# 64-wide attention: another order of value products, turns, scores and the reciprocal copy within a head pair

## The diff under test

On TensorE, the value products come ahead of the second head's turns, the last score step of the pair behind the first two fills of these turns, and the third fill ahead of the next pair's first scores. VectorE takes the value products out ahead of the last maxima. ScalarE does the last exps ahead of the copy of the reciprocals. GpSimd's spreading waits until TensorE has read the reciprocals of the pair before, and VectorE's reciprocal waits until GpSimd has spread those of the pair before.

```diff
-        def spread(p):
+        def spread(p, first=False):
             pool.wait_ge(inverted, p + 1)
+            if not first:
+                pool.wait_ge(t_ready, 7 * p)
...
             if k >= 1:
-                spread(PAIRS * b + k - 1)
+                spread(PAIRS * b + k - 1, first=(k == 1))
...
                 turn(p - 1, k - 1, 0, (2,))
-            scores(p, k, 2)
             if k == MIXED:
                 at, bank = ring_mix(b, 1)
                 mix2(at, bank, at - 1)
+            if k >= 2:
+                sums(p - 2, k - 2, *ring_sums(b, k, last))
             if k:
                 turn(p - 1, k - 1, 1, (0, 1))
-            if k >= 2:
-                sums(p - 2, k - 2, *ring_sums(b, k, last))
+            scores(p, k, 2)
+            if k:
+                turn(p - 1, k - 1, 1, (2,))
             if last < 2:
                 scores(p + 1, k + 1, 0)
             if k:
-                turn(p - 1, k - 1, 1, (2,))
                 spread_rec(p - 1, k - 1)
...
             if k:
                 copy_turned(p - 1, k - 1, 1)
+            exps(p, k, 2)
+            if k:
                 copy_rec(p - 1, k - 1)
-            exps(p, k, 2)
...
-        def invert(p, k):
+        def invert(p, k, first=False):
             dve.wait_ge(exped, 2 + 3 * (p + 1))
+            if not first:
+                dve.wait_ge(rec_spread, p)
             dve.reciprocal(rec[:], total[:, k % 2, :, :]).then_inc(inverted, 1)
...
             if k:
-                invert(p - 1, k - 1)
+                invert(p - 1, k - 1, first=(k == 1))
...
                 take_part(b, k, 1)
-            tops(p, k, 2)
             if k == MIXED:
                 copy_y(b, *ring_mix(b, 1))
             if k >= 2:
                 take_out(p - 2, k - 2, *ring_sums(b, k, last))
+            tops(p, k, 2)
             if last < 2:
                 tops(p + 1, k + 1, 0)
```

## What the kernel has to compute

```python
qkv = x @ W_qkv
q, k, v = split into 16 heads of 64
q, k = (apply_rope(q), apply_rope(k))
dots = jnp.einsum('bhid,bhjd->bhij', q, k) * scale
dots = jnp.where(causal, neg, dots)
attn = jax.nn.softmax(dots, axis=-1)
out = jnp.einsum('bhij,bhjd->bhid', attn, v)
out = jax.nn.relu(out @ W_o1) @ W_o2          # then a layer norm
```

## Where the time went without the edit

| | |
|---|---|
| median of 3 runs | 1458.83 us (1457.54 to 1460.3) |
| the profiled execution | 1457.85 us, span 1456.1 us |
| PE (TensorE matmul) | 1113.2 us (76%) |
| DVE (VectorE) | 867.5 us (60%) |
| ACT (ScalarE) | 602.8 us (41%) |
| POOL (GpSimd) | 557.8 us (38%) |
| L1341 scores, PE | x512, 97.9 us, mean 481 ns |
| L1357 turns, PE | x640, 96.0 us, mean 281 ns |
| L1378 value products, PE | x512, 76.0 us, mean 439 ns |
| L1451 exps, ACT | x256, 131.1 us, mean 531 ns |
| L1462 copies of turned, ACT | x192, 94.1 us, mean 525 ns |
| L1507 mask and maxima, DVE | x256, 119.3 us, mean 517 ns |

### Profiler output for the unedited kernel

One profiled execution on the slowest core, in us unless ns is written; L12 is line 12 of the kernel. 1 busy time (PEld: TensorE's weight loads), 2 busy tenths in 40 slices (PEclk: granted clock), 3 DMA queues, 4 the chain that ended last, 5 costly groups with the idle time before them and its releaser, 6 DMA issues. The chain is left out here.

```text
span 1456.1 us, 21387 instructions
## 1 busy us (share of the span) xinstructions
PE 1113.2 (76%) x5946; PEld 725.3 (50%) x5946; DVE 867.5 (60%) x2113; ACT 602.8 (41%) x1448; POOL 557.8 (38%) x567
## 2 busy tenths in 40 slices
PE   3899279999997599664586378999999997455691
PEld 3676234444443567443465255555555554245471
DVE  5443757777774634369634756656656563587445
ACT  1233126666665033221032427756757566220132
POOL 3577411111110277544275513332323321264374
PEclk9999569999999589875588589999999999675696
DMA  5112200000000311350112212222222221310122
GB/s 173 37 54 52 65 15 22 16 14 22 14 14 11 137 51 52 95 203 0 33 48 67 80 46 71 75 64 72 74 57 76 70 64 32 124 81 4 53 53 70
DMA packets 74538, 85.94 MB, mean 59 GB/s; under 512 B 12112, under 2 KB 54864, under 8 KB 74192
## 3 DMA queue, kind: packets, MB, share of 16 engines
q1 hardware_dynamic: 66512, 68.60, 15.8%
q0 software_dynamic: 7936, 16.27, 4.4%
HBM read 42.09 MB, written 13.37 MB: 38 GB/s over the span
## 5 line engine op out<-in xcount | busy, mean ns | idle before, releaser
L1015 DVE TENSOR_REDUCE a_tops<-ps 128x2 fp32r<-128x1024 f32 x128 | 153.4, 1222 | 45.0 <-PE ps L858 43.1
L976 ACT ACTIVATE a_probs<-ps 128x512 f32<-128x512 f32 x256 | 138.9, 595 | 52.9 <-PE ps L866 48.8
L1462 ACT ACTIVATE a_main_turned<-ps 128x384 f32<-128x384 f32 (+1 forms) x192 | 94.1, 525 | 116.1 <-PE ps L1357 66.8
L1451 ACT ACTIVATE a_main_probs<-ps,a_main_neg_top 128x512 f32<-128x512 f32 (+3 forms) x256 | 131.1, 531 | 22.0 <-DVE a_main_neg_top L1507 22.0
L1507 DVE CUSTOM_DVE_ANT_0 ps<-ps,a_main_mask_row 128x512 f32<-128x512 f32 (+3 forms) x256 | 119.3, 517 | 22.6 <-PE ps L1341 21.8
L1341 PE MATMUL ps<-a_main_k,a_main_q 64*128 64x128 f32 (+3 forms) x512 | 97.9, 481 | 37.0 <-ACT a_main_probs L1451 31.3
L866 PE MATMUL ps<-a_q_all,a_k_one 128*128 128x512 f32 x256 | 102.7, 461 | 3.3 <-ACT a_probs L976 2.2
L858 PE MATMUL ps<-a_k_one,a_q_all 128*128 128x512 f32 x256 | 96.7, 462 | 6.5 <-DMA a_k_one<-a_k_all 3.4
L1357 PE MATMUL ps<-ident,a_main_probs 128*128 128x128 f32 x640 | 96.0, 281 | 3.8 <-ACT a_main_turned L1462 2.2
L1357 PEld LDWEIGHTS ps<-ident,a_main_probs 128*128 128x128 f32 x640 | 70.4, 141 | 46.4 <-ACT a_main_turned L1462 35.4
L1289 POOL TENSOR_TENSOR a_main_k<-a_main_k,a_main_swapped 128x512 f32<-128x512 f32 x32 | 40.6, 1268 | 130.5 <-DMA a_main_swapped<-a_main_part 130.5
(11 more groups left out here) (369 smaller groups left out, 2665.8 us busy)
## 6 DMA issues: line engine op xcount, KB each, us to landing
a_main_swapped<-a_main_part SPq DMA_DIRECT2D x256, 64.0 KB, 2.0
r_w<-in_L_W SPq DMA_DIRECT2D x16, 512.0 KB, 8.3
a_main_v_now<-a_v_all SPq DMA_DIRECT2D x32, 256.0 KB, 2.7
r_bias<-in_L_b SPq DMA_DIRECT2D x2, 2560.0 KB, 16.6
f0a_w<-in_L_W SPq DMA_DIRECT2D x8, 512.0 KB, 6.6
a_k_one<-a_k_all SPq DMA_DIRECT2D x64, 64.0 KB, 2.0
f0b_w<-in_L_W SPq DMA_DIRECT2D x8, 512.0 KB, 7.2
f0a_exp_back<-f0a_back SPq DMA_DIRECT2D x8, 256.0 KB, 5.0
```

Of the source, the lines that this page charges most:

```text
L976: act.activation(probs[:, gi % 2, kc, hh, :], PSC[kc % 2], ACT.Exp, scale=HD8 ** -0.5).then_inc(exped, 1)
L1015: dve.tensor_reduce(tops[:, k % 2, 2 * half:2 * half + 2, ROWS * hh], PTOP[half], AX.X, ALU.max, negate=True).then_inc(top_read, 1)
L1451: last = act.activation(probs[:, k % 2, hh, row:row + keys], PS[bank][:, hh, at:at + keys], ACT.Exp, scale=-1.0, bias=neg_top[:, k % 2, qc ...
L1462: act.activation(turned[:, turned_at(k, hh), row:row + size], PT[(7 * k + n) % 2][:, 0:size], ACT.Copy).then_inc(t_copied, 1)
```

## Measured

Run time went down by 1.2%.

| | before | after |
|---|---|---|
| median | 1458.18 us (1456.51 to 1460.3) | 1440.93 us (1437.47 to 1442.69) |
| ratio, 95% interval | | 0.9878 [0.9855, 0.9901] |
| span of the profiled execution | 1456.1 us | 1439.3 us |

A forecast was written before the change was run, and what follows sets the result against it. The prediction took TensorE to bound the 64-wide attention; about 0.95 us for each of some 31 pairs gave 29.5 us off 1458.18 us, so 1429.3 us. It predicted 1429 us, between 1423 and 1441 us in 8 cases of 10.

The forecast's parts named there:

- The cause: In each 64-wide attention pair, TensorE idles 0.90 us for last exps held behind ScalarE's reciprocal copy; exps first removes it.
- The cover: Behind each pair's last scores, 2.7 us of TensorE work covers 2.3 us of maxima, exps and hand-overs, narrowly.
- The term for each pair: In each attention pair, gain about 0.95 us: the 0.90 us wait and perhaps 0.1 us at the second head's first turns.
- The extra: At the second head's first turns, no longer right behind copies they wait for: perhaps 0.1 us more per pair.
- Gain about 0.95 us for each of some 31 pairs: Over the attention's pairs, the gain of one pair times their count: 29.5 us, so 1429.3 us.
- The way to the other side: VectorE's back-to-back maxima make copies late; TensorE waits 0.2 us per pair more than saved: 1465 us; chance of slower 0.04.

## Afterwards

### Why the prediction was right in direction and too large in size

A gain of 29.5 us was forecast and 17.25 us came. That 1440.93 us lies inside the range of 1423 to 1441 us is luck: 0.07 us were to spare, and two of the four runs (1441.04 and 1442.69 us) lie outside it. The mechanism held; the sum over the pairs did not.

**The cause, which the prediction had right.** It said that TensorE stands idle 0.90 us in each pair because ScalarE does the last exps behind the copy of the reciprocals, and that doing them first takes this wait away. The main cause of the measured gain is that swap: with it alone, in the old order of TensorE and VectorE, the kernel took 1443.77 us and a pair 9.96 us in place of 10.50 (between the first and the last pair's starts the swap alone gained 15.06 of the 17.25 us); with the new order but without the swap it took 1465.07 us, slower than before, and the 0.90 us wait was whole.

**The cover, also right.** The prediction worked out that 2.7 us of TensorE work behind the last scores cover 2.3 us of maxima, exps and hand-overs, narrowly. In the changed kernel's regular pairs TensorE no longer waits for these exps. Behind the last scores it has 1016.73 - 1013.91 = 2.82 us of work, and the exps are through 1016.11 - 1013.91 = 2.20 us after the same moment. With the swap alone 0.36 us of waiting were left, so the new order was needed to take away the rest. Little of this reached the time: with the third fill of turns back behind the next pair's first scores 0.35 us of the wait returned, yet a pair took 9.76 us, only 0.08 us more.

**The term for each pair, slightly off.** It put 0.95 us on each pair: 0.90 and perhaps 0.1 more, as the second head's first turns no longer follow copies that they wait for. A regular pair gained 0.82 us. The extra did not come: from these turns to the next group of matmuls TensorE took 1016.56 - 1015.64 = 0.92 us before and 1013.27 - 1012.36 = 0.91 us after. The rows of before:

```profile
1015.64 0.99 PE L1357 MATMUL ps<-ident,a_main_probs 128*128 128x128 f32 x7
...
1016.56 0.20 PEld L1378 LDWEIGHTS ps<-a_main_turned,a_main_v_now 128*64 128x64 f32 x4 [0.17 <-issue]
1016.56 2.37 PE L1378 MATMUL ps<-a_main_turned,a_main_v_now 128*64 128x512 f32 x16
```

The same seven transposes took 1008.85 - 1008.11 = 0.74 us where a full-array projection follows; what stands at the end of the longer stretch is not a copy but the change from the full array to a half one, with a 0.17 us gap that the rows put down to issue. The new order has one such change more in each pair, since a turn now stands between the last scores and the next pair's first: that turn takes 0.47 us to the next start in place of 0.39. With it put back behind both score steps, which leaves two changes fewer, TensorE saved 0.30 us. The Trainium skill, TensorEngine Tiling (Array Packing), Key Properties, says that a change of tiling mode drains TensorE; the 0.17 us gaps before the 64-row and 64-column weight loads agree with it. That a drain makes them is argued and not shown: gaps of 0.18 and 0.29 us with the same mark stand inside the value products, whose shape does not change. On 20 regular pairs this error is 20 x 0.13 = 2.6 us.

**The step that failed: "Gain about 0.95 us for each of some 31 pairs".** The count treated all pairs as the one that was read. Of 31 intervals 20 are regular, and the other 11 gained 0.9 us in all where 10.4 were forecast; that is most of the missing 12.25 us.

- The two intervals behind VectorE's jump back to its loop's head lost 1.27 and 0.94 us where 0.95 each was to be gained: 4.1 us of the miss. VectorE stands still there for 2.03 us in the first and 1.94 us in the second. Before the change it stood still 1.88 and 1.81 us at the same places. Some 0.89 us of that it spends in every pair waiting for the last exps, and TensorE needed its next result only later: the PSUM bank was free at 993.47, 2.07 us before the value products started at 995.54. Now they come earlier and wait for it. With VectorE's loop written out the changed kernel took 1434.83 us, and these intervals 9.69 and 9.68 us. The same edit in the kernel before changed nothing (1459.45 us): the change had exposed a cost that was hidden. The old wait did not hide it by itself: with the new order alone, where that wait is whole, these intervals took 11.48 and 11.51 us against 10.65 elsewhere, and with the swap alone 10.60 and 10.62 against 9.96. The Trainium skill, Runtime: NRT & Kernel Launch, Instruction fetch mechanics, says that a taken branch whose target lies outside the fetched pages stalls until the target is fetched; the stop of 2.03 us at the jump, gone without it, agrees. A packet on the instruction queue starts as VectorE stops (985.87 us, 0.53 us long), and with the loop written out there is none at that place; what fills the rest of the 2.03 us is not shown.
- The three pairs with the output mix gained 0.35 us each in place of 0.95 (1.8 us of the miss). TensorE waits there 0.33 us ahead of the value products, and 0.52 in place of 0.40 us ahead of the mix, both for VectorE's taking of a projection; together that is 0.45 of the 0.60 us missing in each.
- The second interval of the stage lost 1.18 us in place of gaining 0.95 (2.1 us). There are no value products yet, so the last turns wait 1.13 us for a copy, and then TensorE's granted clock falls. It was 0.50 from 886 to 888 us, where it was 1.00 before the change.
- The three intervals of 9.92 us miss 1.1 us, and they too became 9.68 or 9.69 with VectorE's loop written out; what delays them in the loop stays open. The first interval of the stage gained 0.05 us (0.9 us); one near its end gained 1.39 us, more than forecast: there no projection is left behind the last scores, so the wait before the change had been 1.60 us, and it went whole.

**The way to the other side.** The prediction feared that VectorE, with the last and the next first maxima back to back, would bring the copies late in every pair. The price was 0.2 us more in each pair than was saved. In regular pairs it did not come: the matmuls of TensorE's turns carry no such wait there. The same chain, VectorE late and copies late, did act behind the jump.

### What to carry to other kernels

Follow a wait to the instruction that its releaser itself stood behind: here a copy that nobody needed soon stood ahead of exps that TensorE was waiting for, and the swap of two calls gave most of the gain. Before multiplying one steady period by its count, list the periods that are different (loop heads, extra work, the first and the last): an order that is tighter uncovers what the old one hid, here the stop of an engine at its loop's jump. And an order that shortens a chain can pay for it in changes of the array's shape, so read the gaps at those changes too.

### What the runs showed of the hardware that was not expected

The jump back of a loop kept VectorE still for 1.81 to 2.19 us, at both jumps of all five kernels that have the loop. In the changed kernel (2.03 us) the named releaser of that wait had long been done, a packet on the instruction queue started with the stop, and with the loop written out the stop was gone.

In a regular pair of the changed kernel the weight loads of TensorE show gaps of 0.17 us, marked as issue, where half-array matmuls (value products, last scores, first scores) follow the full-array turns, and also where the turns follow the value products. In the kernel before, full-array loads behind a 64-row score step show 0.33 us (983.19). Two 64-row score steps back to back took 1.49 us (1012.37 - 1010.88) where, with a turn between them, the starts show 0.64 us for the one and 1.06 us for the other.

In the changed kernel the granted clock fell from 1.00 to 0.50, that is to 1.2 from 2.4 GHz, behind a stretch in which TensorE was busy for 1.04 of 2 us (windows of after: PE, PEld, DVE, ACT and POOL busy with counts, clock, DMA share, GB/s):

```profile
884.00:886.00 2.00, 1.04 (x5) 0.68 (x7) 0.87 (x4) 1.74 (x7) 1.27 (x1) 0.91 0.40 98
886.00:888.00 2.00, 2.00 (x7) 0.69 (x4) 0.42 (x1) 0.95 (x5) 0.92 (x1) 0.50 0.13 33
```

The next pair's first scores took 1.94 us there instead of 1.13.
